# The issue of a group's rows of maxima is shared by the queue engine and ScalarE

## The chip, the cores and the metric

One core of one Trainium2 chip runs the kernel. The metric is device time in microseconds, the median of several runs.

## The reference

Four sequences of 512 tokens with 256 features pass through a cross attention with 16 heads of 16 features, and then through a mixture of 32 experts, of which each token takes four, beside a shared expert.

```
att = einsum('bhqd,bhkd->bhqk', qh, kh) / sqrt(16)
att = softmax(att, axis=-1)
y   = einsum('bhqk,bhkd->bhqd', att, vh)
x   = x + y @ Wc.T + bc
x   = x + ffn(layernorm(x))      # router, top 4 of 32 experts, shared expert
```

## The kernel before

The attention is cut into 16 groups of four heads of one sequence, and a group into 16 slots, one for 128 rows of one head. Each slot does a 512-wide matmul for scores (L676), an exponential on ScalarE (L914), and 25 slots ahead of it a matmul for the maxima (L688) with a maximum over it on VectorE (L1301); scores and maxima have three banks each. When the 16 maxima of a group are there, VectorE splits them into three bf16 parts and turns them (L1173). Four small transfers (L510) then bring the turned rows into the operand `qs`, as three more rows beneath the 96 rows of the split projections, so that the score matmul subtracts the maximum itself. TensorE waits for the four transfers of a group ahead of the group's first score matmul (slot 0 of the group). The transfers stand in the program seven slots before that, at the slots of `ROW_SLOT`; each engine goes through the same list of slots in its own program order, and semaphores bind the engines together.

Of the kernel before, what the change touches and what calls it, by code (L numbers as in the profile page):

```python
# [34 lines left out]
P = 128  # L35
# [16 lines left out]
SHIFT_ROW = BLOCKS * HD  # L52
ROWS = SHIFT_ROW + 3

GH = 4
GROUPS = B * H // GH
BG = H // GH
# [84 lines left out]
def through(*stage):  # L142

    return STAGE_NO[stage] + 1
# [22 lines left out]
ROW_SLOT = {UNITS * g - AHEAD + UNITS + 2: g for g in range(GROUPS)}  # L167
QUARTERS = P // 32
# [7 lines left out]
def quads(n):  # L176

    return -(-n // GH)
# [9 lines left out]
def build(nc, x, ctxn, ctxT, wkT, wqT, wcT, bk, bq, bc, rwT, rb, sgT, suT, sdT, wall, out):  # L188
# [4 lines left out]
    with ExitStack() as ctx:  # L193
        def sb(name, shape, dt=F32):
            return ctx.enter_context(nc.sbuf_tensor(name, shape, dt))
# [4 lines left out]
        def sem(name):  # L200
            return ctx.enter_context(nc.semaphore(name))
# [4 lines left out]
        qs = [weights[:, i * words:(i + 1) * words].bitcast(BF16).rearrange("p (h t) -> p h t", h=H) for i in (0, 1)]  # L206
# [60 lines left out]
        mturn = sb("mturn", [P, 32 * QT], BF16)  # L267
# [72 lines left out]
        msp = sem("msp")  # L340
        shift = [sem(f"shift{i}") for i in range(2)]
# [55 lines left out]
        def slots():  # L397
            return range(FIRST_SLOT, LAST_SLOT + 1)
# [24 lines left out]
        def load_x(eng, b):  # L423

            eng.dma_start(xres[:, b * QT:(b + 1) * QT, :],
                          x[b * T:(b + 1) * T, :].rearrange("(k p) d -> p k d", p=P)).then_inc(ld_x[b], 16)

        def stack_share(eng, b, name, c, blocks):

            n = projection_no(b, name, c)  # L430
            eng.wait_ge(parts_out[n % 2], 16 * (n // 2 + 1))
            dst, which = (qs[b % 2], Q_PART) if name == "Q" else (ks[b % 2], K_PART)
            for i in blocks:
                eng.dma_start(dst[i:SHIFT_ROW:BLOCKS, c * H // C:(c + 1) * H // C, :],
                              parts_d[b, int(name == "Q"), which[i], c * P:(c + 1) * P].rearrange("(h d) t -> d h t", d=HD))\
                    .then_inc(opnd_first[c], 16)

        def load_numbers(eng, ap, top, why):

            return nc.values_load_multi_w_load_instructions(ap, engines=(eng.engine,), min_val=0, max_val=top,  # L440
                                                            skip_runtime_bounds_check_because=why)[1]
# [26 lines left out]
        def _(sp):  # L468
            def load_ctx(b):
                if b:  # L470
                    sp.wait_ge(misc_full, through("K", b - 1, 1))
                sp.dma_start(cT[:, :, :], ctxT[:, b * T:(b + 1) * T].rearrange("(c p) t -> p c t", p=P)).then_inc(ld_cT, 16)

            def load_values(b):
                if b:
                    sp.wait_ge(v_rdy, b)
                sp.dma_start(cn[:, :, :], ctxn[b * T:(b + 1) * T, :].rearrange("(k p) d -> p k d", p=P)).then_inc(ld_cn, 16)
# [9 lines left out]
            def store_parts(b, name, c):  # L487
                n = projection_no(b, name, c)
                sp.wait_ge(split, n + 1)
                sp.dma_start(parts_d[b, int(name == "Q"), :, c * P:(c + 1) * P, :].rearrange("s p t -> p s t"),  # L490
                             part[n % 2][:, :, :]).then_inc(parts_out[n % 2], 16)
# [11 lines left out]
                             parts_d[b, int(name == "Q"), which[i]].rearrange("(h d) t -> d h t", d=HD))\  # L503
                    .then_inc(opnd[b % 2], 16)

            def shift_rows(g):
                b, gg = divmod(g, BG)
                sp.wait_ge(msp, g + 1)
                for k in range(QUARTERS):
                    sp.dma_start(qs[b % 2][SHIFT_ROW:ROWS, gg * GH:(gg + 1) * GH, k * P:(k + 1) * P],  # L510
                                 mturn[32 * k:32 * k + 3 * GH, :]).then_inc(shift[g % 2], 16)

            for s in slots():
                for name, *arg in STAGES_AT.get(s, ()) if s < -AHEAD else STAGES_AT.get(s - STORE_LATER, ()):
                    if name in ("K", "Q") and (s < -AHEAD or arg[0]):
                        b, c = arg
                        store_parts(b, name, c)
                        if (name, c) == ("K", 1) and b + 1 < B:
                            load_ctx(b + 1)
                        if b == 0:  # L520
                            stack_share(sp, b, name, c, range(BLOCKS if c else BLOCKS // 2))
                if s in ROW_SLOT:
                    shift_rows(ROW_SLOT[s])
                if s == -2:
                    load_values(1)
                if s in (0, 2):
                    load_x(sp, 2 + s // 2)
                if s == 4:
                    sp.dma_start(wc[:, :, :], wcT.rearrange("(c p) n -> p c n", p=P)).then_inc(ld_wc, 16)
                    sp.dma_start(rw_s[:, :, :], rwT.rearrange("(c p) n -> p c n", p=P)).then_inc(ld_wc, 16)  # L530
                    sp.dma_start(rb_s[:, :], rb).then_inc(ld_wc, 16)
                if s == 24:
                    load_values(2)
                if s == UNITS * BG + 12:
                    load_values(3)
                if s == 12:
                    sp.wait_ge(zero_rdy, 1)
                    sp.dma_start(slot_rows[NO_TOKENS:NO_TOKENS + P, :], zeros[:, :]).then_inc(filled, 16)
                if s == UNITS * BG * (B - 2) + 20:

                    sp.wait_ge(misc_full, through("Q", B - 1, 1))
                    sp.wait_ge(v_rdy, B)
                    sp.wait_ge(split, 4 * B)
                    for i in range(2):
                        sp.wait_ge(parts_out[i], 16 * 2 * B)
                    sp.dma_start(sg, sgT.rearrange("(c p) n -> p c n", p=P)).then_inc(ld_sh, 16)
                    sp.dma_start(su, suT.rearrange("(c p) n -> p c n", p=P)).then_inc(ld_sh, 16)
                    sp.dma_start(sd, sdT.rearrange("(c p) n -> p c n", p=P)).then_inc(ld_sh, 16)
                if s == ALL:

                    sp.wait_ge(pv_done, quads(ALL))
                    q = E * WORDS // 4
                    for i in range(4):
                        sp.dma_start(weights[:, i * q:(i + 1) * q], wall[:, i * q:(i + 1) * q]).then_inc(ld_w, 16)
                b, u = divmod(s, UNITS * BG)
                if 1 <= b + 1 < B and (b or u):
                    block, odd = divmod(u - STACK_FROM, STACK_GAP)
                    if 0 <= block < 2 * BLOCKS and not odd:
                        stack_block(b + 1, "KQ"[block // BLOCKS], block % BLOCKS)
# [8 lines left out]
            def tile_rows_from(k):  # L568

                return load_numbers(sp, tile_row_i[0:1, bass.ds(k, UNROLL)], NO_TOKENS, "a tile starts within its expert's rows")  # L570
# [26 lines left out]
        def _(pe):  # L597
# [189 lines left out]
            def load_offsets(k, n):  # L787

                return load_numbers(pe, offs[0:1, bass.ds(k, n)], (E - 1) * WORDS, OFFSETS_BOUNDED)
# [65 lines left out]
        def _(act):  # L855
# [32 lines left out]
            def router_exp(b):  # L888
                act.wait_ge(r_sub, b + 1)
                act.activation(logits[:, :, :], logits[:, :, :], ACT.Exp).then_inc(r_exp, 1)  # L890
# [10 lines left out]
            for s in slots():  # L901
                g, u = divmod(s - LAG, UNITS)
                g -= 1
                if u == 0 and 0 <= g < GROUPS:

                    act.wait_ge(pv_done, quads(UNITS * (g + 1)))
                    if g:
                        act.wait_ge(misc_full, through("YT", g - 1))
                    act.copy(o_sb[:, :], o_bank[0][:, :]).then_inc(o_rdy, 1)
                if 0 <= s < ALL:  # L910
                    act.wait_ge(s_full, s + 1)
                    if s >= P_RING:
                        act.wait_ge(pv_done, quads(s - P_RING + 1))
                    act.activation(expo[s % P_RING], s_bank[s % S_BANKS][:, :], ACT.Exp, scale=SCALE).then_inc(exp_done, 1)  # L914
                for st in STAGES_AT.get(s - 1, ()):
                    stage(*st)
                for b, slot in ROUTE_SLOT.items():
                    if s == slot + 2:
                        router_exp(b)

            def beside(third):

                if third in LATE_STAGES:
                    stage(*LATE_STAGES[third])
                if third == LATE_ROUTE:
                    router_exp(B - 1)
# [559 lines left out]
```

## Time and profile before

| what | value |
| --- | --- |
| time, median of 3 runs | 579.38 us (577.78 to 579.45) |
| time of the profiled execution | 582.37 us |
| its span | 580.6 us |
| TensorE matmul busy | 516.6 us, 89% |
| VectorE busy | 386.3 us, 67% |
| ScalarE busy | 310.6 us, 53% |
| 55 to 320 us (the score slots): TensorE, VectorE, ScalarE busy | 244.09, 203.83, 164.29 us of 265 |
| granted clock in that stretch | 0.96 |
| exponentials (L914) waiting for score matmuls (L676) | 97.8 us in 88 waits |
| weight loads of L676 waiting for exponentials (L914) | 30.9 us in 42 waits |

The span is one execution as the profiler saw it. Busy times of the engines overlap. A wait is idle time of one engine, put down to what released it last. PEld is TensorE's weight load, which overlaps matmuls, and SPq is the queue engine's instruction stream, in which a transfer is issued.

### The profile page before, as it was taken

What the parts mean: (1) busy time and instruction counts of PE and PEld (TensorE: products, weight loads), DVE (VectorE), ACT (ScalarE), POOL (GpSimd) and SP (SyncE); (2) the same over time, 40 slices, a digit from 0 to 9 for tenths busy, and PEclk for the clock granted to TensorE, in tenths of its full rate; (3) what the DMA queues carried; (4) which work ended last, traced back from release to release, by engine and by line L of the source; (5) the groups of instructions that cost most, each with busy time, mean ns of one, the idle gap of its engine ahead of it and who ended that gap; (6) DMA issues with size and microseconds to landing.
All of it is one profiled execution on the core that took longest, in us unless ns stands there. A gap on an engine that the chain in (4) does not pass through costs nothing. (4 is left out here: it accounts for less than half of the span.)

```text
span 580.6 us, 11249 instructions
## 1 busy us (share of the span) xinstructions
PE 516.6 (89%) x2811; PEld 298.9 (51%) x2812; DVE 386.3 (67%) x1231; ACT 310.6 (53%) x642; POOL 273.6 (47%) x370
## 2 busy tenths in 40 slices
PE   4376998998999889989999899999999999999991
PEld 2132223333433333333433465549999999999661
DVE  3567697768978878888793348136666666666287
ACT  2211666675566455655658321127777777778200
POOL 5812650251722381702444543715777778777300
PEclk9857899999999899997999999999999999999997
DMA  6465284035600149300201798955555556555596
GB/s 197 145 205 180 84 200 92 29 92 137 136 12 29 55 148 267 94 1 20 77 3 58 292 427 323 303 169 150 177 167 176 174 160 184 173 168 158 190 358 231
DMA packets 60104, 90.57 MB, mean 156 GB/s; under 512 B 8262, under 2 KB 50854, under 8 KB 59558
## 3 DMA queue, kind: packets, MB, share of 16 engines
q1 hardware_dynamic: 47862, 64.72, 37.2%
q0 software_dynamic: 7680, 21.37, 10.2%
q10 hardware_dynamic: 4528, 4.07, 2.1%
q8 instruction: 16, 0.26, 0.2%
q14 instruction: 18, 0.15, 0.1%
HBM read 55.56 MB, written 34.28 MB: 155 GB/s over the span
## 5 line engine op out<-in xcount | busy, mean ns | idle before, releaser
L1301 DVE TENSOR_REDUCE mx<-m_bank 128x1 f32<-128x512 f32 x256 | 163.7, 681 | 59.7 <-PE m_bank L688 58.8
L914 ACT ACTIVATE weights<-s_bank 128x512 f32<-128x512 f32 x256 | 141.3, 604 | 98.4 <-PE s_bank L676 97.8
L688 PE MATMUL m_bank<-weights 96*128 96x512 bf16 x256 | 103.3, 408 | 29.4 <-DVE mx L1301 16.0
L1130 POOL DMA_INDIRECT choice_rows<-late,dest_k x96 | 94.4, 983 | 33.6 <-POOL dest_k L1122 22.3
L676 PE MATMUL s_bank<-weights 99*128 99x512 bf16 x256 | 98.6, 393 | 6.5 <-DMA weights<-mturn 5.0
L805 PE MATMUL m_bank<-late,early 128*128 128x128 f32 x768 | 101.5, 275 | 0.6 <-ACT early L946 0.6
L805 PEld LDWEIGHTS m_bank<-late,early 128*128 128x128 f32 x768 | 93.4, 192 | 0.9 <-ACT early L946 0.8
L1089 POOL DMA_INDIRECT slot_rows<-xrow,slot_i x64 | 62.4, 975 | 65.3 <-DVEq L1292 46.0
L702 PE MATMUL o_bank<-weights 128*32 128x512 f32 x512 | 70.6, 624 | 0.0
L688 PEld LDWEIGHTS m_bank<-weights 96*128 96x128 bf16 x256 | 29.3, 115 | 79.1 <-DVE mx L1301 48.7
L676 PEld LDWEIGHTS s_bank<-weights 99*128 99x128 bf16 x256 | 25.9, 102 | 66.8 <-ACT weights L914 30.9
L1419 DVE TENSOR_TENSOR late<-m_bank,late 128x128 f32<-128x128 f32 x96 | 28.0, 292 | 47.7 <-ACT late L957 47.5
L946 ACT COPY early<-weights 128x512 f32 x96 | 58.3, 608 | 2.5 <-DVE early L1389 2.5
L419 POOL TENSOR_TENSOR early<-early 128x512 f32<-128x512 f32 x12 | 13.9, 1157 | 87.4 <-ACT early L870 87.4
L932 ACT ACTIVATE early<-s_bank 128x512 f32<-128x512 f32 x16 | 9.6, 597 | 62.0 <-PE s_bank L735 62.0
L1408 DVE COPY late<-s_bank 128x256 f32<-128x256 f32 x96 | 40.2, 419 | 0.4 <-PE s_bank L795 0.4
L795 PE MATMUL s_bank<-ident,late 128*128 128x128 f32 x192 | 36.5, 273 | 0.8 <-DVE early L1389 0.8
L1389 DVE TENSOR_TENSOR early<-m_bank,early 128x512 f32<-128x512 f32 x16 | 11.0, 690 | 37.2 <-PE m_bank L735 28.8
L795 PEld LDWEIGHTS s_bank<-ident,late 128*128 128x128 f32 x192 | 26.9, 141 | 11.0 <-DVE early L1389 1.7
L967 ACT ACTIVATE late<-s_bank,chosen 128x256 f32<-128x256 f32 x48 | 22.8, 474 | 16.6 <-DVE chosen L1422 11.6
L735 PE MATMUL s_bank<-xn2T,early 128*128 128x512 f32 x64 | 30.3, 595 | 0.0
L967 ACT ACTIVATE late<-misc,chosen 128x256 f32<-128x256 f32 x48 | 22.8, 474 | 13.9 <-PE misc L815 11.1
(169 smaller groups left out, 732.5 us busy)
## 6 DMA issues: line engine op xcount, KB each, us to landing
late<-slot_rows SPq DMA_DIRECT2D x96, 134.0 KB
weights<-in_wall SPq DMA_DIRECT2D x4, 3072.0 KB, 22.4
weights<-parts SPq DMA_DIRECT2D x36, 256.0 KB, 5.4
weights<-choice_rows SPq DMA_DIRECT2D x16, 512.0 KB, 5.7
parts<-early SPq DMA_DIRECT2D x16, 384.0 KB, 2.5
slot_rows<-zeros SPq DMA_DIRECT2D x33, 134.0 KB, 2.9
weights<-parts SPq DMA_DIRECT2D x18, 128.0 KB, 2.6
early<-in_ctxT SPq DMA_DIRECT2D x4, 512.0 KB, 5.5
```

The costliest lines, as they stand in the source:

```text
L676: pe.matmul(s_bank[s % S_BANKS][:, :], ks[b % 2][0:ROWS, h, t * P:(t + 1) * P], qs[b % 2][0:ROWS, h, :], start=True, stop=True).then_inc(s ...
L688: pe.matmul(m_bank[n % M_BANKS][:, :], qs[b % 2][0:SHIFT_ROW, h, t:T:QT], ks[b % 2][0:SHIFT_ROW, h, :], start=True, stop=True).then_inc(m_ ...
L702: mm = pe.matmul(o_bank[0][32 * j:32 * (j + 1), :], vaug[b % 2][:, t, h + j, :], expo[(first + j) % P_RING], start=t == 0, stop=t == QT - 1)
L795: mm = pe.transpose(s_bank[r % 2][:, i * P:(i + 1) * P], xg[:, r, i * P:(i + 1) * P], ident[:, :])
L805: mm = pe.matmul(m_bank[q][:, a * P:(a + 1) * P], gate_up[q][:, 2 * i + a, :], xT[q][:, i, :], start=i == 0, stop=i == C - 1)
L914: act.activation(expo[s % P_RING], s_bank[s % S_BANKS][:, :], ACT.Exp, scale=SCALE).then_inc(exp_done, 1)
L946: act.copy(gate_up[r % 2], weights[:, bass.ds(w, 2 * C * EH)].rearrange("p (c n) -> p c n", c=2 * C))\
L967: act.activation(yo[:, o, :], [s_bank[2], misc][r % 2][:, 0:D], ACT.Copy, scale=chosen[:, bass.ds(k - DEPTH, 1), 0]).then_inc(yo_rdy, 1)
L1089: pool.indirect_dma_start(slot_rows, bass.IndirectOffsetOnAxis(ap=slot_i[:, n:n + 1], axis=0), xrow[:, t, :], None).then_inc(scattered, 16)
L1130: pool.indirect_dma_start(choice_rows, bass.IndirectOffsetOnAxis(ap=dest_k[r][:, 0:1], axis=0), yo[:, r, :], None).then_inc(z_out[r], 16)
L1301: dve.tensor_reduce(mx[:, g % 2, t * GH + j:t * GH + j + 1], m_bank[n % M_BANKS][:, :], AX.X, ALU.max, negate=True).then_inc(m_done, 1)
L1408: dve.tensor_copy(xT[r % 2], s_bank[r % 2][:, 0:D].rearrange("p (c t) -> p c t", c=C)).then_inc(x_rdy, 1)
```

## The change

The function that issues the transfers takes the engine and the quarters as arguments. The queue engine issues quarters 0 and 1 where it issued all four. ScalarE issues quarters 2 and 3 in the same slot, after that slot's exponential and after the other work that the slot gives it. Both wait for the same semaphore of VectorE, and TensorE still waits for all four.

```diff
+        def shift_rows(eng, g, quarters):
+
+            b, gg = divmod(g, BG)
+            eng.wait_ge(msp, g + 1)
+            for k in quarters:
+                eng.dma_start(qs[b % 2][SHIFT_ROW:ROWS, gg * GH:(gg + 1) * GH, k * P:(k + 1) * P],
+                              mturn[32 * k:32 * k + 3 * GH, :]).then_inc(shift[g % 2], 16)
...
-            def shift_rows(g):
-                b, gg = divmod(g, BG)
-                sp.wait_ge(msp, g + 1)
-                for k in range(QUARTERS):
-                    sp.dma_start(qs[b % 2][SHIFT_ROW:ROWS, gg * GH:(gg + 1) * GH, k * P:(k + 1) * P],
-                                 mturn[32 * k:32 * k + 3 * GH, :]).then_inc(shift[g % 2], 16)
...
                 if s in ROW_SLOT:
-                    shift_rows(ROW_SLOT[s])
+                    shift_rows(sp, ROW_SLOT[s], range(QUARTERS // 2))
...
                 for b, slot in ROUTE_SLOT.items():
                     if s == slot + 2:
                         router_exp(b)
+                if s in ROW_SLOT:
+                    shift_rows(act, ROW_SLOT[s], range(QUARTERS // 2, QUARTERS))
```

## Rows read from the trace of the kernel before

**Rows 1.** Instructions of the tile mturn: duration in ns, minimum/median/maximum; first and last start.
```profile
L510 SPq DMA_DIRECT2D weights<-mturn x64: 697/698/794, 50.3 to 307.1; - x64
```

**Rows 2.** Waits from 55 to 320 us: total us, times, longest.
```profile
PEld s_bank L676 <- DMA weights<-mturn: 8.7, 12, 1.0
...
PE s_bank L676 <- DMA weights<-mturn: 5.0, 8, 1.8
```

**Rows 3.** Timeline around one group: start us, us, engine, line, idle before and releaser.
```profile
203.45 2.06 ACT L914 ACTIVATE weights<-s_bank 128x512 f32<-128x512 f32 x4 [0.16 <-PE s_bank L676]
...
208.23 0.46 DVE L1173 STREAM_TRANSPOSE mturn<-msplit 128x128 bf16<-128x128 bf16 x1
...
208.72 2.96 SPq L510 DMA_DIRECT2D weights<-mturn  x4
...
209.43 0.38 PE L676 MATMUL s_bank<-weights 99*128 99x512 bf16 x1
...
213.19 0.39 PE L676 MATMUL s_bank<-weights 99*128 99x512 bf16 x1 [0.39 <-DMA weights<-mturn]
```

## The prediction

> In the attention stretch TensorE, VectorE and ScalarE run in a ring of three score banks and three banks for the maxima, and none is busy all the time. The four transfers are issued behind one another at 0.70 us each [rows 1]. TensorE's weight loads wait 8.7 us for them and its matmuls 5.0 us, in 12 and 8 of 16 groups, and the longest wait of a matmul is 1.8 us [rows 2]. Two queues bring the last transfer about 1.4 us earlier, which should end nearly all of this: some 0.3 to 0.9 us a group.
>
> What it costs lies on ScalarE. In program order its two issues stand behind the exponential of the slot seven before the group, and must wait until VectorE has turned the maxima. But ScalarE runs ahead of VectorE. In the group shown, that exponential is the third of the four that begin at 203.45 and ends near 205.0, while the turn ends at 208.69 [rows 3]. So ScalarE would stand 3.7 us and issue for 1.4 us more, to 210.1; the next exponential (about 0.5 us) would end at 210.7. The score matmul of the third slot before the group needs the bank which that exponential empties; it started at 209.43 and would start some 1.3 us later. The group's first matmul, at 213.19, gets 0.4 to 0.9 us back since its rows have landed. Net the group ends about 0.5 us later. VectorE's maxima hang on the same order of TensorE and slip with it. Over 15 groups I take 0.3 to 0.8 us each, about 7 us; the first group has no exponentials before it and gains about 1.4 us. The sum is about +5 us.
>
> The strongest way to the other side is that ScalarE's idle time and the three banks cover its stand, so that only the shorter wait for rows remains: 1.4 us at the first group and about 5 us over the others, which gives 573 us.
>
> I expect 584.5 us, between 576.5 and 592; faster by over 0.3% with a chance of 0.22, within 0.3% 0.18, slower by over 0.3% 0.60.

## The result, and the profile after

The changed kernel is slower.

| | before | after |
| --- | --- | --- |
| median | 579.41 us (577.78 to 579.67, 4 runs) | 596.57 us (589.69 to 598.22, 4 runs) |
| ratio, 95% interval | | 1.028 (1.0235 to 1.0325) |
| profiled execution, span | 582.37 us, 580.6 us | 597.00 us, 595.2 us |
| mean granted clock of the profiled execution | 0.958 | 0.941 |

The last heads' value matmuls begin at 321.29 us in the trace before and at 336.31 us in the trace after, 15.02 us later, and the spans differ by 14.6 us. So all of the loss in the trace arises in the attention, where the changed transfers stand.

The instructions on the tile of turned rows, after (duration in ns, minimum/median/maximum; first and last start), answer to [rows 1]:

```profile
L443 ACTq DMA_DIRECT2D weights<-mturn x32: 714/724/1321, 50.2 to 319.6; - x32
L443 SPq DMA_DIRECT2D weights<-mturn x32: 697/726/789, 50.4 to 319.6; - x32
```

An issue costs ScalarE as much as the queue engine, 0.72 us, and it stands in ScalarE's own order of work. The Trainium skill, "DMA: Bandwidth & Descriptors", section "Issuing engines are not separate DMA queues", says that starting transfers from several engines at once saves only the time that issuing takes. The trace shows that saving: the queue engine's part went from four issues in 2.96 us to two in 1.47 us.

The waits of the kernel after from 55 to 340 us (total us, times, longest), answering to [rows 2]:

```profile
ACT weights L915 <- PE s_bank L677: 80.3, 58, 9.4
...
PEld s_bank L677 <- ACT weights L915: 58.0, 73, 1.8
...
ACT weights L915 <- issue: 38.5, 10, 5.3
...
PE s_bank L677 <- ACT weights L915: 17.3, 21, 1.5
...
PE s_bank L677 <- DMA weights<-mturn: 2.0, 1, 2.0
```

The waits for the rows are gone but for one, that of the first group (before, 5.0 us of the matmuls and 8.7 us of the weight loads, which partly overlap). In their place TensorE's weight loads and score matmuls wait for the exponentials: 58.0 and 17.3 us, where they had 30.9 and 1.4 us before. ScalarE's own waits have a new line of 38.5 us in ten pieces, put down to "issue": its stand until the turn and its two issues.

The timeline of the kernel after around the group of [rows 3] (start us, us, engine, line, idle before and releaser):

```profile
215.75 0.47 DVE L1176 STREAM_TRANSPOSE mturn<-msplit 128x128 bf16<-128x128 bf16 x1
...
216.25 1.47 SPq L443 DMA_DIRECT2D weights<-mturn  x2
216.25 1.49 ACTq L443 DMA_DIRECT2D weights<-mturn  x2
...
216.72 0.41 PE L689 MATMUL m_bank<-weights 96*128 96x512 bf16 x1 [1.02 <-DVE mx L1304]
...
217.84 1.57 ACT L915 ACTIVATE weights<-s_bank 128x512 f32<-128x512 f32 x3 [5.28 <-issue]
...
218.49 0.61 PE L677 MATMUL s_bank<-weights 99*128 99x512 bf16 x1 [1.37 <-ACT weights L915]
...
220.31 1.94 PE L703 MATMUL o_bank<-weights 128*32 128x512 f32 x8
...
222.18 1.12 PE L632 MATMUL misc<-ident,late 128*128 128x128 f32 x4
...
223.94 0.63 PE L677 MATMUL s_bank<-weights 99*128 99x512 bf16 x1
```

The turn ends at 216.22. ScalarE has stood 5.28 us when its next exponential begins. The score matmul three slots before the group starts 2.27 us after the turn's end (0.74 us before the change), and the group's first score matmul, the last row, 7.72 us after it (4.50 before). The stand explains 1.5 of these 3.2 us more. The rest shows in the durations: matmuls take 0.61 to 0.63 us where they took 0.38, and eight value matmuls 1.94 us where 1.06 to 1.07 is usual. TensorE runs at the lower level of its clock, 1.2 in place of 2.4 GHz.

How often that happens shows by stretches from one turn to the next. The columns are the stretch, its length, busy time of TensorE, weight loads, VectorE, ScalarE and GpSimd, then the granted clock, the DMA share and GB/s. Six stretches of the kernel before:

```profile
83.40:99.10 15.70, 13.65 (x78) 4.76 (x76) 11.60 (x24) 10.33 (x20) 4.90 (x4) 1.00 0.54 122
...
133.90:149.80 15.90, 15.72 (x85) 6.20 (x84) 13.66 (x32) 9.64 (x19) 3.49 (x4) 1.00 0.69 150
...
165.50:183.70 18.20, 17.30 (x97) 7.34 (x96) 12.78 (x28) 11.88 (x23) 2.92 (x3) 1.00 0.07 24
183.70:208.20 24.50, 20.53 (x91) 7.20 (x90) 21.17 (x50) 12.65 (x24) 11.14 (x12) 0.93 0.16 55
208.20:224.00 15.80, 14.42 (x79) 6.01 (x80) 12.12 (x24) 9.63 (x19) 8.61 (x9) 1.00 0.75 233
...
275.60:291.00 15.40, 15.19 (x86) 6.43 (x85) 12.04 (x25) 9.87 (x20) 6.73 (x7) 1.00 0.20 73
```

And the same six of the kernel after:

```profile
84.40:101.20 16.80, 14.80 (x78) 5.30 (x76) 11.68 (x24) 10.05 (x19) 4.90 (x4) 0.90 0.44 103
...
137.30:157.40 20.10, 18.47 (x86) 7.09 (x85) 13.98 (x33) 9.84 (x19) 3.54 (x4) 0.83 0.57 119
...
173.00:193.80 20.80, 18.78 (x98) 8.03 (x97) 12.94 (x30) 11.29 (x22) 2.94 (x3) 0.92 0.06 21
193.80:215.80 22.00, 18.84 (x91) 6.83 (x89) 20.34 (x50) 12.42 (x23) 11.54 (x12) 1.00 0.18 62
215.80:235.30 19.50, 17.22 (x80) 6.91 (x81) 12.30 (x25) 9.90 (x19) 8.54 (x9) 0.82 0.85 240
...
286.80:304.90 18.10, 16.45 (x86) 6.64 (x85) 12.22 (x24) 9.84 (x19) 6.74 (x7) 0.91 0.17 62
```

Five stretches had the full clock before and 0.82 to 0.92 after. They take 95.3 us where they took 81.0: 14.3 us. The fourth row goes the other way and gives 2.5 us back with the clock from 0.93 to 1.00. The other nine stretches together differ by about 2 us. The loss in the trace therefore sits where the clock fell. A stretch with a lower clock also holds its stand: in these five, TensorE's busy time grew by 9.4 us with nearly equal numbers of matmuls, and its idle time by 4.9 us. Over all 15 stretches the same view gives these sums, first before and then after:

```profile
sum 254.76, PE 231.95 PEld 86.51 DVE 202.45 ACT 151.25 POOL 96.51; mean PE 15.46 PEld 5.77 DVE 13.50 ACT 10.08 POOL 6.43
...
sum 268.56, PE 238.88 PEld 89.07 DVE 202.50 ACT 148.23 POOL 96.80; mean PE 15.93 PEld 5.94 DVE 13.50 ACT 9.88 POOL 6.45
```

They grew by 13.8 us: TensorE's busy time by 6.9 us and its idle time by 6.9 us.

### The profile page after: what moved, and what is told of

The parts are those of the page before. It is cut to its first block, busy times and chain, and to the rows that moved or that the text cites. A ratio compares the mean times of both kernels' runs of the same rounds, so it can differ in the third digit from the quotient of the medians.

```text
span 595.2 us, 11249 instructions
## 1 busy us (share of the span) xinstructions
PE 523.7 (88%) x2811; PEld 301.5 (51%) x2812; DVE 385.9 (65%) x1231; ACT 307.4 (52%) x642; POOL 273.9 (46%) x370
## 4 chain that ended last, share of the span: by engine, by line
PE 71%; DVE 15%; issue 4%; DMA 4%; ACTq 3%; ACT 3%; SPq 0%; POOL 0%; DVEq 0%
PE m_bank L806 14%; PE o_bank L703 9%; PE s_bank L677 7%; PE m_bank L689 7%; DVE mx L1304 4%; PE misc L617 4%; PE s_bank L736 4%; PE m_bank L736 4%; PE s_bank L816 4%; PE misc L816 4%; PE s_bank L796 3%; ACTq L443 3%; PE misc L640 2%; PE o_bank L758 2%; PE m_bank L758 2%
## 5 line engine op out<-in xcount | busy, mean ns | idle before, releaser
L915 ACT ACTIVATE weights<-s_bank 128x512 f32<-128x512 f32 x256 | 138.6, 606 | 119.1 <-PE s_bank L677 80.3
L689 PE MATMUL m_bank<-weights 96*128 96x512 bf16 x256 | 105.5, 417 | 25.6 <-DVE mx L1304 12.8
L677 PE MATMUL s_bank<-weights 99*128 99x512 bf16 x256 | 101.9, 404 | 19.3 <-ACT weights L915 17.3
L703 PE MATMUL o_bank<-weights 128*32 128x512 f32 x512 | 73.5, 648 | 0.0
L1067 POOL TENSOR_SCALAR rstd<-mv 128x4 f32<-128x4 f32 x8 | 2.2, 278 | 66.9 <-DVE mv L1201 66.9
L970 ACT ACTIVATE late<-s_bank,chosen 128x256 f32<-128x256 f32 x48 | 22.8, 474 | 16.5 <-DVE chosen L1425 11.6
```

The source lines that it names most:

```text
L677: pe.matmul(s_bank[s % S_BANKS][:, :], ks[b % 2][0:ROWS, h, t * P:(t + 1) * P], qs[b % 2][0:ROWS, h, :], start=True, stop=True).then_inc(s ...
L689: pe.matmul(m_bank[n % M_BANKS][:, :], qs[b % 2][0:SHIFT_ROW, h, t:T:QT], ks[b % 2][0:SHIFT_ROW, h, :], start=True, stop=True).then_inc(m_ ...
L703: mm = pe.matmul(o_bank[0][32 * j:32 * (j + 1), :], vaug[b % 2][:, t, h + j, :], expo[(first + j) % P_RING], start=t == 0, stop=t == QT - 1)
```

## Experiments

Three things can be the cost: the wait for the turn in ScalarE's order, the two issues, or only both together; and beside them the clock.

**The wait alone.** The queue engine issues all four transfers; ScalarE only waits.

```diff
-                    shift_rows(sp, ROW_SLOT[s], range(QUARTERS // 2))
+                    shift_rows(sp, ROW_SLOT[s], range(QUARTERS))
...
-                    shift_rows(act, ROW_SLOT[s], range(QUARTERS // 2, QUARTERS))
+                    act.wait_ge(msp, ROW_SLOT[s] + 1)
```

> The queue engine issues all four transfers again; ScalarE only waits, at the changed place, until VectorE has turned the maxima. Theory A (the wait and the two issues behind it cost together, since the three score banks cover one of them but not both): in the group whose turn ended at 208.69 us ScalarE would be free at 208.7, its next exponential would end at about 209.3, and the score matmul that started at 209.43 would hardly move; 579 to 583 us. Rival B (the wait in ScalarE's order costs by itself): the larger part of the 17 us remains, 588 us or more. Rival C (the 1.5 us of issue are the cost wherever they stand): 579 us.

Measured: 579.52 us, ratio 0.9993 (0.9966 to 1.002). The timeline of this kernel around the same group:

```profile
205.58 2.96 SPq L443 DMA_DIRECT2D weights<-mturn  x4
205.58 1.57 ACT L915 ACTIVATE weights<-s_bank 128x512 f32<-128x512 f32 x3 [3.70 <-DVE mturn L1176]
...
206.29 0.38 PE L677 MATMUL s_bank<-weights 99*128 99x512 bf16 x1
...
210.03 0.39 PE L677 MATMUL s_bank<-weights 99*128 99x512 bf16 x1 [0.36 <-DMA weights<-mturn]
```

ScalarE stands 3.70 us here, and the score matmul follows the turn's end (205.55) by 0.74 us, exactly as before the change. The score banks cover this wait. In its 13 waits of this kind ScalarE stood 30.6 us, and none of it reached the end. Rival B falls.

**The issue alone.** The queue engine issues all four; ScalarE issues two of the same shape in the changed place without a wait, from a constant into a spare tile.

```diff
+                for k in range(2):
+                    row = 3 * (2 * g + k)
+                    act.dma_start(spare[row:row + 3, :, :], identb[32 * k:32 * k + 3 * GH, :]).then_inc(spared, 16)
```

> The queue engine issues all four transfers; ScalarE issues two transfers of the same shape in the changed place, from a constant into a spare tile that nothing reads, with no wait before them. The wait alone left the time where it was (579.5 us). Theory A (wait and issue cost together): the issue is over before VectorE has turned the maxima, 579 to 584 us. Rival C (1.5 us of issue in ScalarE's order are the cost): 588 us or more.

Measured: 579.64 us, ratio 1.0005 (0.9965 to 1.0044). The instructions on the spare tile, columns as above, show the same price of an issue:

```profile
L897 ACTq DMA_DIRECT2D spare<-identb x32: 714/723/1322, 42.3 to 302.9; - x32
```

Rival C falls too: 32 issues of 0.72 us on ScalarE cost nothing where no wait stands in front of them. The stretch of the same group, columns as in the tables of stretches:

```profile
204.89:222.92 18.03, 17.07 (x80) 6.89 (x81) 12.22 (x24) 9.53 (x18) 8.55 (x9) 0.81 0.80 249
```

TensorE didn't stand for ScalarE here, and yet its matmuls took 0.62 to 0.63 us right behind a stand of 1.01 us for VectorE, and the stretch took 2.2 us more than before the change. So the clock of a group can also fall without the stand that the change makes.

**One issue behind the wait.** ScalarE issues one transfer, the queue engine three (the two ranges become `range(QUARTERS - 1)` and `range(QUARTERS - 1, QUARTERS)`).

> As the change, but ScalarE issues one of the four transfers and the queue engine three. Theory A: ScalarE is held 0.75 us after the turn in place of 1.5, so TensorE stands for about 0.7 us and not 1.4 before the score matmul three slots ahead of the group; the clock hardly falls and the time is 578 to 586 us. A cost proportional to the issue would give half of the 17 us, 588 us.

Measured: 579.29 us, ratio 0.9989 (0.9959 to 1.0018). Its waits for the turn and for the rows, 55 to 340 us:

```profile
ACT weights L915 <- DVE mturn L1176: 32.8, 10, 4.5
...
PE s_bank L677 <- DMA weights<-mturn: 2.0, 1, 2.0
```

The waits for the rows are gone as with two issues, and yet in total nothing is gained. The second issue, 0.72 us more in each group, brings the whole 17 us: the cost isn't proportional to the issue. In the group of [rows 3] TensorE stood 0.60 us for ScalarE here (1.37 with two issues), and the clock fell in that stretch too, to 0.90.

**Two issues, three slots later.** `if s - 3 in ROW_SLOT` for ScalarE's part.

> As the change, but ScalarE issues its two transfers three slots later, behind the exponential of the fourth slot before the group, when the turn is done or nearly so. Theory A: almost no wait is left in front of the issue, so ScalarE is held 1.5 us where it runs least ahead; 577 to 584 us. Rival B: the wait is gone, 576 to 580 us. Rival C: the issue remains, 588 us or more.

Measured: 582.49 us, ratio 1.0029 (0.9989 to 1.007). Rival C falls here as well: most of the loss is gone with both issues still on ScalarE and both still behind the wait for the turn, only later in its order; whether the last 3 us are a loss, the interval doesn't say.

**TensorE kept busy in its stand.** The changed kernel with the maxima matmul repeated five times into the next free bank, thrown away, four slots before each group but the first and the last.

```diff
+                    if s > 0 and s % UNITS == UNITS - 4 and n + 1 < ALL:
+                        pe.wait_ge(m_done, n + 2 - M_BANKS)
+                        for _ in range(FILLERS):
+                            pe.matmul(m_bank[(n + 1) % M_BANKS][:, :], qs[b % 2][0:SHIFT_ROW, h, t:T:QT],
+                                      ks[b % 2][0:SHIFT_ROW, h, :], start=True, stop=True)
```

> The change as it is, but TensorE repeats the maxima matmul five times into the next free bank, four slots before each group but the first, in the stand that it has there while ScalarE is held (the wait was 1.46 and 1.37 us in two groups). The next matmul overwrites the bank, so the work is thrown away. Theory A2 (most of the 17 us is TensorE at the lower granted clock after these stands, since five groups in which the clock was 0.82 to 0.92 and was 1.00 before lost 14 of 15 us): in spite of about 16 us more of matmul work the time falls to 582 to 592 us and the clock of the five groups is back near 1.00. Rival (the clock is only a sign of the stand, and the stand itself is the loss): no fall, 596 to 612 us.

Measured: 587.67 us, ratio 1.0135 (1.007 to 1.0199) to the kernel before, 8.9 us below the change as it is. The timeline around the same group:

```profile
209.68 1.49 ACTq L444 DMA_DIRECT2D weights<-mturn  x2
...
210.74 1.27 PE L695 MATMUL m_bank<-weights 96*128 96x512 bf16 x5 [0.18 <-DVE mx L1310]
...
211.27 1.57 ACT L921 ACTIVATE weights<-s_bank 128x512 f32<-128x512 f32 x3 [5.27 <-issue]
...
211.92 0.39 PE L678 MATMUL s_bank<-weights 99*128 99x512 bf16 x1
...
212.95 1.06 PE L709 MATMUL o_bank<-weights 128*32 128x512 f32 x8
...
214.88 0.38 PE L678 MATMUL s_bank<-weights 99*128 99x512 bf16 x1
```

The five stretches of this kernel that answer to those in which the clock had fallen, columns as above; the fourth is that of this group:

```profile
79.84:95.06 15.22, 14.43 (x83) 5.41 (x81) 11.62 (x24) 9.94 (x19) 4.97 (x4) 1.00 0.49 108
...
131.49:151.67 20.18, 19.83 (x91) 7.76 (x90) 13.87 (x32) 9.94 (x19) 3.52 (x4) 0.83 0.50 119
...
167.65:187.17 19.52, 18.26 (x103) 7.96 (x102) 12.86 (x28) 11.30 (x22) 2.92 (x3) 1.00 0.06 21
...
209.19:225.70 16.51, 15.37 (x85) 6.60 (x86) 12.11 (x25) 9.84 (x19) 8.55 (x9) 1.00 0.84 261
...
277.38:293.96 16.58, 16.20 (x91) 6.97 (x90) 12.12 (x24) 9.84 (x19) 6.70 (x7) 1.00 0.19 68
```

This is the cleanest pair. ScalarE stands 5.27 us (5.28 without the repeats), and the score matmul starts 2.27 us after the turn's end (209.65), the very same delay. But the value matmuls take 1.06 us and not 1.94, the group's first score matmul comes 5.23 us after the turn (7.72 without, 4.50 before), and the stretch lasts 16.5 us at clock 1.00, where it lasted 19.5 at 0.82 and 15.8 before the change. Of the 3.7 us that this group lost, about 0.7 thus go with the late exponentials and 3.0 with the clock. In four of the five stretches the clock is back at 1.00, and together they last 67.8 us, where they lasted 75.2 us without the repeats and 65.1 us before the change. The repeats don't keep the clock everywhere: the stretch of the second row still ran at 0.83. The four runs of this kernel had mean clocks of 0.961 to 0.967, those of the change 0.941 to 0.958.

**The same repeats in the kernel before.**

> The kernel before with the same five repeated matmuls, four slots before each group but the first, thrown away again. On the changed kernel they took the time from 596.6 to 587.7 us. Theory A2 (they help there because TensorE stands and its clock falls after it): here TensorE doesn't stand in this place, so the work is a cost, 580 to 592 us. Rival (more matmuls help this kernel anyway): below 578 us.

Measured: 586.14 us, ratio 1.012 (1.0077 to 1.0163). Without ScalarE's stand the repeats cost 6.5 us, so they don't help this kernel by themselves. With the repeats in both, the change costs 1.5 us in place of 17, and the intervals of the two ratios overlap; the repeats hold TensorE up in the kernel before as well, so this isn't the direct loss by itself. Nor do the repeats always keep a group's clock. The stretch of the same group in this kernel:

```profile
209.16:228.36 19.20, 18.24 (x85) 7.16 (x86) 12.22 (x25) 9.63 (x19) 8.53 (x9) 0.82 0.82 239
```

Here the clock fell behind a stand of 1.01 us for VectorE, ahead of the five repeats, which took 2.32 us where the five took 1.27 above.

## Why the prediction was wrong

It forecast a slower kernel, 584.5 us with 576.5 to 592; measured were 596.57 us. The direction and the way in which ScalarE's stand reaches TensorE held; the price of TensorE's clock was left out, and two forecast gains didn't come.

- *ScalarE would stand until VectorE has turned the maxima and then issue for 1.4 us.* Right: 3.7 + 1.4 us were forecast for the group whose turn ended at 208.69 us before the change (216.22 us after it), and there ScalarE's gap between two exponentials measured 5.28 us.
- *The score matmul three slots before the group would slip by 1.3 us.* Right: in the same group it started 2.27 us after the turn's end in place of 0.74, 1.5 us later.
- *The earlier rows would end TensorE's waits for them.* Right for all groups but the first: the matmuls' waits went from 5.0 us to 2.0 and the weight loads' from 8.7 us to none. But no gain in time came of it. With one of the four transfers on ScalarE and three on the queue engine the same waits were gone as well, and the kernel took 579.3 us against 579.6.
- *Net a group would lose about 0.5 us, 0.3 to 0.8.* This is the step that failed. It took the stand to cost its own length, and all matmuls behind it to run as fast as before. In the group just named, after TensorE had stood 1.02 us for VectorE and 1.37 us for ScalarE, the matmuls took 0.61 to 0.63 us where they had taken 0.38, and the stretch from this group's turn to the next became 19.5 us at a granted clock of 0.82 in place of 15.8 us at 1.00. With five matmuls whose result is thrown away put into that stand, and the exponentials just as late, the stretch was 16.5 us at 1.00. So the direct loss was within the forecast here (about 0.7 us), and the 3.0 us that went with the clock were missing.
- *The first group would gain 1.4 us.* Wrong, but small: its first score matmul came 4.87 us after the turn's end, where it came 4.69 us after it before the change. ScalarE's two issues took 2.12 us there, its longest issue 1.32 us, and TensorE still waited 1.97 us for the rows (1.79 before).

The main cause of the 17 us is thus the pair of wait and two issues in ScalarE's order, in front of exponentials that TensorE's score banks need; and a large part of its price, about half by the estimates below, is TensorE's clock. Neither half costs anything alone: with only the wait on ScalarE the kernel took 579.5 us, with only two issues there and no wait 579.6 us, with wait and one issue 579.3 us, and with wait and two issues 596.6 us. The three score banks hide a stand until the turn, because ScalarE is ahead by about that much (with the wait alone it stood 3.70 us in that group, and the score matmul came 0.74 us after the turn's end, as before the change); the issues begin only when that lead is used up, and with two of them TensorE stands behind them and its clock falls in more groups. Of the 15 stretches from turn to turn two are below the full clock in both profiles; of the others one was below it before and five after the change, and these five hold 14.3 of the 14.6 us by which the spans differ, with 2.5 us given back in another. The Trainium skill, "TensorE: Matmul & The Clock Gate", section "Part 1: The HAM clock gate (the 'warmup' mystery)", says that the clock is granted by how busy TensorE has lately been. The trace of the change agrees, with matmuls of 0.38 us before the two stands and 0.61 us after them.

How the 17 us divide over the whole kernel is only estimated. In the two traces the 15 stretches grew by 13.8 us: TensorE's busy time in them by 6.9 us for the same matmuls (235 score matmuls in both), which goes with the clock, and its idle time by 6.9 us, which holds the stands and also what slower matmuls make others wait. And one of the four runs of the change had the same mean clock as the profiled run of before, 0.958, and took 589.7 us; five runs of the kernel before at that clock took 581.5 to 582.4 us, on other occasions. By this some 8 us are the direct loss, where about 5 us were forecast in all, and the other 9 the clock. Five thrown-away matmuls a group in TensorE's stand took 8.9 us off the change, though they cost the kernel before 6.5 us.

That the change lowers the clock is seen in whole runs: three of its four had mean clocks of 0.941 to 0.947, and 44 runs of the kernel before on two other occasions had 0.952 to 0.970. In a single group it isn't the change alone. The clock of the group named above also fell with only the two issues on ScalarE and no wait (its stretch lasted 18.0 us at 0.81), and in the kernel before with the thrown-away matmuls (19.2 us at 0.82), both times behind a stand of 1.01 us for VectorE; in the kernel before as it is, it stayed at 1.00 behind such a stand. Why a stand tips it in one trace and not in another stays open.

## What to carry to other kernels

In this kernel two issues on ScalarE cost nothing where it had a lead, and 17 us right behind a wait that used the lead up. Before putting a transfer on another engine, ask what its wait stands in front of in that engine's order, and how much lead is left there; a later place can be far cheaper: three slots later the same two issues took 582.5 us in place of 596.6, though that is still no gain over the 579.6 us of the kernel before. Where a change makes TensorE stand longer, let the range of the forecast allow for matmuls at the lower clock behind the stand, here 0.61 to 0.63 us in place of 0.38.

## What the runs showed that was not expected

Adding matmuls made a kernel faster: five thrown-away matmuls ahead of each of 14 groups, 70 in all, took the changed kernel from 596.6 to 587.7 us. And the loss is a step, not a slope: with the wait on ScalarE and no issue behind it the kernel took 579.5 us, with one issue 579.3 us, and with two, 0.72 us more on ScalarE in a group, 596.6 us.
